# Values and copy-out for two graphs at once, flips in halves, the low half of h on VectorE, a new order

### Which function is being tuned?

```python
B, N, D, H = 128, 128, 256, 8                      # x: (B, N, D), adj: (B, N, N) int32
# layer 0
q, k, v = (x @ Wq + bq), (x @ Wk + bk), (x @ Wv + bv)          # split into 8 heads of 32
scores = q @ k.T / sqrt(32); scores = where(adj == 0, -inf, scores)
h = softmax(scores) @ v                             # per head, heads joined
x = layernorm((h @ Wo + bo) + x) * gamma + beta
# layer 1, on that x
nx = layernorm(x) * ln1_g + ln1_b
q, k, v = nx @ wq + bq, nx @ wk + bk, nx @ wv + bv
bias = where(adj > 0, 0.1 * adj * adj, -inf)
out = softmax(q @ k.T / sqrt(32) + bias) @ v
x1 = x + (out @ wo + bo)
n2 = layernorm(x1) * ln2_g + ln2_b
return x1 + gelu(n2 @ w1 + b1) @ w2 + b2            # exact gelu, 1024 hidden
```

### What does the change do?

`values` makes the products of two graphs (half = 0 or 1) into all 512 columns of its bank, and `out_hi` and `out_lo` copy out both graphs in one operation. `flip` is called for one half of the heads at a time. `split_h`, which makes the low part of the hidden layer, moves from GpSimd to VectorE. The bodies of the four engines and the list of jobs have a new order; part of each body is moved from the start of one iteration to the end of the one before or the other way round, which the indices show. The four bodies below are those of TensorE, ScalarE, VectorE and GpSimd, in this order, with their new lines; the old ones stand in the kernel above.

```diff
@@ -31,11 +31,11 @@
...
 JOBS = [
...
+    ("MLP2", 0, 3), ("QKV0", 4, 0), ("MLP2", 1, 3), ("QKV0", 5, 0), ("T1", 0, 1), ("WO1", 0, 2), ("T1", 1, 1),
+    ("WO1", 1, 2), ("QKV1", 0, 1), ("QKV1", 1, 1), ("QKV1", 2, 1), ("QKV1", 3, 1), ("QKV1", 4, 1), ("QKV1", 5, 1),
+    ("T2", 0, 2), ("T2", 1, 2), ("MLP1", 0, 2), ("MLP1", 1, 2), ("MLP1", 2, 2), ("MLP1", 3, 2), ("MLP1", 4, 2),
+    ("MLP1", 5, 2), ("MLP1", 6, 2), ("MLP1", 7, 2), ("WO0", 0, 0), ("WO0", 1, 0), ("QKV0", 0, -1), ("QKV0", 1, -1),
+    ("QKV0", 2, -1), ("QKV0", 3, -1),
 ]
...
-def earlier(l, b, g, k):
+def earlier(l, b, g, k, n=G):
 
 
     while True:
         g -= k
         while g < 0:
-            g += G
+            g += n
...
-            def flip(l, b, g):
-                if exists(b):
-                    before = earlier(l, b, g, 1)
-                    for c in (0, 1):
-                        pe.wait_ge(norm_done[l], 2 * slot(b, g) + c + 1)
-                        if before:
-                            pe.wait_ge((pt_a, pt_b)[c][before[0]], slot(*before[1:]) + 1)
-                        for j in range(HC):
-                            last = nc.tensor.transpose(ps_t[c][:, j * N:(j + 1) * N],
-                                                       pm[:, g % 2, c * HC + j, :], ident[:, :])
-                        last.then_inc(pt_full[l], 1)
-
-            def values(l, b, g):
-                if exists(b):
-                    n = slot(b, g)
-                    if g == 0:
-                        taken(pe, b, f"QKV{l}", 5)
-                    need(pe, pt_a[l], n + 1)
-                    need(pe, pt_b[l], n + 1)
+            def flip(l, b, g, c):
+                if exists(b):
+                    pe.wait_ge(norm_done[l], 2 * slot(b, g) + c + 1)
                     before = earlier(l, b, g, 1)
                     if before:
-                        pe.wait_ge(ot_lo[before[0]], slot(*before[1:]) + 1)
-                    for h in range(H):
-                        j = h % HC
-                        last = mm(ps_o[j * HD:(j + 1) * HD, (h // HC) * N:(h // HC + 1) * N],
-                                  v[l][:, g, h * HD:(h + 1) * HD], pt[:, g % 2, place(h), :], start=True, stop=True)
+                        pe.wait_ge((pt_a, pt_b)[c][before[0]], slot(*before[1:]) + 1)
+                    for j in range(HC):
+                        last = nc.tensor.transpose(ps_t[c][:, j * N:(j + 1) * N],
+                                                   pm[:, g % 2, c * HC + j, :], ident[:, :])
+                    last.then_inc(pt_full[l], 1)
+
+            def values(l, b, half):
+                if exists(b):
+                    if half == 0:
+                        taken(pe, b, f"QKV{l}", 5)
+                    before = earlier(l, b, half, 1, 2)
+                    if before:
+                        pe.wait_ge(ot_lo[before[0]], 2 * before[1] + before[2] + 1)
+                    for g in (2 * half, 2 * half + 1):
+                        pe.wait_ge(pt_a[l], slot(b, g) + 1)
+                        pe.wait_ge(pt_b[l], slot(b, g) + 1)
+                        for h in range(H):
+                            j, at = h % HC, (h // HC) * 2 * N + g % 2 * N
+                            last = mm(ps_o[j * HD:(j + 1) * HD, at:at + N],
+                                      v[l][:, g, h * HD:(h + 1) * HD], pt[:, g % 2, place(h), :], start=True, stop=True)
                     last.then_inc(pv_done[l], 1)
 
...
-                    pe.wait_ge(ot_lo[l], slot(b, 2 * j + 1) + 1)
+                    pe.wait_ge(ot_lo[l], 2 * b + j + 1)
...
             def body(i):
+                mlp_down(i - 3, 0); flip(Y, i - 2, 1, 0); flip(Y, i - 2, 1, 1); qkv(X, i, 4); scores(Y, i - 2, 3)
+                values(Y, i - 2, 0); mlp_down(i - 3, 1); mlp_down(i - 3, 2); flip(Y, i - 2, 2, 0)
+                flip(Y, i - 2, 2, 1); scores(X, i, 0); mlp_down(i - 3, 3); qkv(X, i, 5); flip(Y, i - 2, 3, 0)
+                flip(Y, i - 2, 3, 1); scores(X, i, 1); flip_rows("T1", i - 1, 0); out_proj(Y, i - 2, 0)
+                flip_rows("T1", i - 1, 1); values(Y, i - 2, 1); flip(X, i, 0, 0); flip(X, i, 0, 1); scores(X, i, 2)
+                out_proj(Y, i - 2, 1); qkv(Y, i - 1, 0); qkv(Y, i - 1, 1); qkv(Y, i - 1, 2); flip(X, i, 1, 0)
+                flip(X, i, 1, 1); qkv(Y, i - 1, 3); scores(X, i, 3); values(X, i, 0); flip(X, i, 2, 0)
+                qkv(Y, i - 1, 4); flip(X, i, 2, 1); qkv(Y, i - 1, 5); flip_rows("T2", i - 2, 0)
+                flip_rows("T2", i - 2, 1); scores(Y, i - 1, 0); flip(X, i, 3, 0); mlp_up(i - 2, 0); mlp_up(i - 2, 1)
+                flip(X, i, 3, 1); scores(Y, i - 1, 1); values(X, i, 1); mlp_up(i - 2, 2); mlp_up(i - 2, 3)
                 mlp_up(i - 2, 4); mlp_up(i - 2, 5); mlp_up(i - 2, 6); mlp_up(i - 2, 7); out_proj(X, i, 0)
+                out_proj(X, i, 1); flip(Y, i - 1, 0, 0); flip(Y, i - 1, 0, 1); qkv(X, i + 1, 0); qkv(X, i + 1, 1)
+                qkv(X, i + 1, 2); scores(Y, i - 1, 2); qkv(X, i + 1, 3)
...
-            def out_hi(l, b, g):
-                if exists(b):
-                    sc.wait_ge(pv_done[l], slot(b, g) + 1)
-                    nc.scalar.activation(ot[0][:, :, g * N:(g + 1) * N],
-                                         ps_o[:, 0:C * N].rearrange("p (c q) -> p c q", c=C),
+            def out_hi(l, b, half):
+                if exists(b):
+                    sc.wait_ge(pv_done[l], 2 * b + half + 1)
+                    nc.scalar.activation(ot[0][:, :, 2 * half * N:2 * (half + 1) * N],
+                                         ps_o[:, :].rearrange("p (c t) -> p c t", c=C),
                                          ACT.Copy).then_inc(ot_hi[l], 1)
 
...
             def body(i):
+                qk_hi_out(Y, i - 2, 1); qk_hi_out(Y, i - 2, 2); copy_pt(X, i - 1, 1); qk_hi_out(Y, i - 2, 3)
+                exp(X, i - 1, 3, 0); exp(X, i - 1, 3, 1); copy_pt(X, i - 1, 2); hi("T2", i - 3, 0); hi("T2", i - 3, 1)
+                out_hi(X, i - 1, 0); copy_pt(X, i - 1, 3); exp(Y, i - 2, 0, 0); exp(Y, i - 2, 0, 1); gelu(i - 3, 0)
+                gelu(i - 3, 1); gelu(i - 3, 2); gelu(i - 3, 3); gelu(i - 3, 4); out_hi(X, i - 1, 1); gelu(i - 3, 5)
+                gelu(i - 3, 6); x_hi(i, 0); x_hi(i, 1); gelu(i - 3, 7); exp(Y, i - 2, 1, 0); qk_hi_out(X, i, 0)
+                qk_hi_out(X, i, 1); exp(Y, i - 2, 1, 1); qk_hi_out(X, i, 2); copy_pt(Y, i - 2, 0); qk_hi_out(X, i, 3)
+                exp(Y, i - 2, 2, 0); copy_pt(Y, i - 2, 1); exp(Y, i - 2, 2, 1); out_hi(Y, i - 2, 0)
+                exp(Y, i - 2, 3, 0); exp(Y, i - 2, 3, 1); copy_pt(Y, i - 2, 2); exp(X, i, 0, 0); exp(X, i, 0, 1)
+                copy_pt(Y, i - 2, 3); hi("T1", i - 1, 0); exp(X, i, 1, 0); hi("T1", i - 1, 1); out_hi(Y, i - 2, 1)
+                exp(X, i, 1, 1); copy_pt(X, i, 0); exp(X, i, 2, 0); qk_hi_out(Y, i - 1, 0); exp(X, i, 2, 1)
...
-            def out_lo(l, b, g):
-                if exists(b):
-                    dve.wait_ge(ot_hi[l], slot(b, g) + 1)
-                    cols_g = slice(g * N, (g + 1) * N)
-                    tt(ot[1][:, :, cols_g], ps_o[:, 0:C * N].rearrange("p (c q) -> p c q", c=C),
-                       ot[0][:, :, cols_g].bitcast(F32), ALU.subtract).then_inc(ot_lo[l], 1)
+            def out_lo(l, b, half):
+                if exists(b):
+                    dve.wait_ge(ot_hi[l], 2 * b + half + 1)
+                    cols_h = slice(2 * half * N, 2 * (half + 1) * N)
+                    tt(ot[1][:, :, cols_h], ps_o[:, :].rearrange("p (c t) -> p c t", c=C),
+                       ot[0][:, :, cols_h].bitcast(F32), ALU.subtract).then_inc(ot_lo[l], 1)
...
+            def split_h(b, m):
+                if exists(b):
+                    dve.wait_ge(h_hi, FC * b + m + 1)
+                    taken(dve, b, "MLP1", m)
+                    tt(hh[1][:, m, :], hf[:, m % 2, :], hh[0][:, m, :].bitcast(F32),
+                       ALU.subtract).then_inc(h_lo, 1)
+
             def body(i):
+                recip(X, i - 1, 2); qk_lo(Y, i - 2, 1); copy_pt(X, i - 1, 1); qk_lo(Y, i - 2, 2)
+                mask_scores(X, i - 1, 3, 0); mask_scores(X, i - 1, 3, 1); qk_lo(Y, i - 2, 3); norm_rows(2, i - 3)
+                v_out(Y, i - 2, 0); recip(X, i - 1, 3); v_out(Y, i - 2, 1); lo("T2", i - 3, 0); lo("T2", i - 3, 1)
+                mask_scores(Y, i - 2, 0, 0); copy_pt(X, i - 1, 2); mask_scores(Y, i - 2, 0, 1); out_lo(X, i - 1, 0)
+                copy_pt(X, i - 1, 3); mask0(i); mask_scores(Y, i - 2, 1, 0); mask_scores(Y, i - 2, 1, 1)
+                split_h(i - 3, 0); recip(Y, i - 2, 0); split_h(i - 3, 1); split_h(i - 3, 2); split_h(i - 3, 3)
+                split_h(i - 3, 4); out_lo(X, i - 1, 1); split_h(i - 3, 5); split_h(i - 3, 6); x_lo(i, 0); x_lo(i, 1)
+                residual("WO0", i - 1, 0); residual("WO0", i - 1, 1); norm_stats(0, i - 1); qk_lo(X, i, 0)
+                qk_lo(X, i, 1); split_h(i - 3, 7); recip(Y, i - 2, 1); copy_pt(Y, i - 2, 0); norm_rows(0, i - 1)
```

(53 more changed lines are left out.)

### What did one profiled run look like?

One profiled execution on the slowest core, in us unless ns is written; L12 is line 12 of the kernel. 1 busy time (PEld: TensorE's weight loads), 2 busy tenths in 40 slices (PEclk: granted clock), 3 DMA queues, 4 the chain that ended last, 5 costly groups with the idle time before them and its releaser, 6 DMA issues.

```text
span 2339.7 us, 58882 instructions
## 1 busy us (share of the span) xinstructions
PE 2217.5 (95%) x19008; PEld 1906.6 (81%) x19008; DVE 1867.4 (80%) x7045; ACT 1848.4 (79%) x5902; POOL 1619.8 (69%) x1165
## 2 busy tenths in 40 slices
PE   6789999999999999999999999999999999999987
PEld 5678888888888888888888888888888888888776
DVE  5798888888888789887889888889888879888741
ACT  4678889878888888888888888888888978888862
POOL 2567787667777677777677777676778676778742
PEclk7899999999999999999999999999999999999998
DMA  4001101101100101100101110101110101100000
GB/s 124 28 28 37 33 15 37 36 27 36 31 20 29 36 27 36 31 23 26 36 27 36 31 31 19 36 27 36 33 35 13 36 27 36 36 31 5 24 10 18
DMA packets 80767, 72.78 MB, mean 31 GB/s; under 512 B 3008, under 2 KB 72256, under 8 KB 80704
## 3 DMA queue, kind: packets, MB, share of 16 engines
q1 hardware_dynamic: 80704, 71.98, 10.1%
HBM read 55.20 MB, written 16.78 MB: 31 GB/s over the span
## 4 chain that ended last, share of the span: by engine, by line
PE 89%; DVE 4%; issue 4%; POOL 2%; ACT 1%; DMA 0%; DVEq 0%; POOLq 0%; SPq 0%; ACTq 0%
PE ps_j L414 62%; PE ps_s L374 10%; PE ps_t L390 8%; PE ps_o L406 6%; PE ps_j L425 3%; DVE pm L718 1%; DVE actl L748 1%; POOL pm L863 1%; ACT pm L531 0%; POOL hl L916 0%; PE ps_o L344 0%; POOL kp1l L871 0%; DVE stats L799 0%; DMA pm<-in_wv 0%; ACT kp0h L573 0%
## 5 line engine op out<-in xcount | busy, mean ns | idle before, releaser
L531 ACT ACTIVATE pm<-pm,nmax 128x128 f32<-128x128 f32 x2048 | 795.6, 398 | 81.0 <-DVE nmax L718 76.7
L863 POOL TENSOR_TENSOR pm<-pm,rinv 128x512 f32<-128x512 f32 x512 | 544.3, 1081 | 431.9 <-DVE rinv L729 431.8
L718 DVE CUSTOM_DVE_ANT_0 pm<-ps_s,m 128x128 f32<-128x128 f32 x2048 | 464.7, 284 | 58.0 <-PE ps_s L374 49.1
L531 ACT ACTIVATION_READ_ACCUMULATOR pm<-pm,nmax 128x1 f32 x2048 | 400.8, 196 | 0.0
L916 POOL TENSOR_TENSOR hl<-hf,hh 128x512 fp32r<-128x512 f32 x256 | 343.2, 1344 | 40.7 <-ACT hf L608 28.8
L390 PE MATMUL ps_t<-ident,pm 128*128 128x128 f32 x2048 | 275.7, 278 | 21.5 <-POOL pm L863 21.2
L414 PE MATMUL ps_j<-w2h,hh 128*128 128x256 f32 x1024 | 292.3, 285 | 2.8 <-POOL hl L916 2.8
L414 PE MATMUL ps_j<-w2h,hl 128*128 128x256 f32 x1024 | 288.3, 282 | 0.0
L414 PE MATMUL ps_j<-w2l,hh 128*128 128x256 f32 x1024 | 288.3, 282 | 0.0
L545 ACT ACTIVATE oth<-ps_o 128x256 fp32r<-128x256 f32 x256 | 98.8, 386 | 225.4 <-PE ps_o L406 225.2
L390 PEld LDWEIGHTS ps_t<-ident,pm 128*128 128x128 f32 x2048 | 231.3, 142 | 42.8 <-POOL pm L863 30.8
(11 more groups left out here) (148 smaller groups left out, 6726.8 us busy)
## 6 DMA issues: line engine op xcount, KB each, us to landing
xTr<-in_xT SPq DMA_DIRECT2D x32, 512.0 KB, 3.6
xy<-in_x SPq DMA_DIRECT2D x32, 512.0 KB, 4.0
out<-x SPq DMA_DIRECT2D x32, 512.0 KB, 2.9
m<-in_adj SPq DMA_DIRECT2D x32, 256.0 KB, 2.8
a<-in_adj SPq DMA_DIRECT2D x32, 256.0 KB, 4.2
r<-in_wo SPq DMA_DIRECT2D x2, 256.0 KB, 6.5
x<-in_w SPq DMA_DIRECT2D x1, 512.0 KB, 9.0
v<-in_w SPq DMA_DIRECT2D x1, 512.0 KB, 7.5
```

What stands on the lines that cost most here:

```text
L531: last = nc.scalar.activation(pm[:, g % 2, h, :], pm[:, g % 2, h, :], ACT.Exp, bias=nmax[:, g % 2, h:h + 1], scale=-1.0, accum_out=rsum[:, ...
L718: last = nc.vector.tensor_tensor_reduce(out=pm[:, g % 2, h, :], in0=ps_s[c][:, j * N:(j + 1) * N], in1=m[:, g, :], scale=1.0, scalar=3e38, ...
L863: tt(pm[:, g % 2, hs, :], pm[:, g % 2, hs, :], rinv[:, g % 2, hs].rearrange("p (h a) -> p h a", a=1).to_broadcast([P, HC, N]), ALU.mult).t ...
```

### How long did it take before?

| | before |
|---|---|
| time, median of 3 runs | 2339.82 us (2336.93 to 2341.52) |
| time of the profiled execution | 2341.47 us |
| its span in the trace | 2339.7 us |
| TensorE matmul busy | 2217.5 us (95%), 19008 matmuls |
| TensorE weight loads busy | 1906.6 us (81%) |
| VectorE busy | 1867.4 us (80%) |
| ScalarE busy | 1848.4 us (79%) |
| GpSimd busy | 1619.8 us (69%) |
| mean granted TensorE clock | 0.980 |
| chain of waits that ended last | TensorE 89%, VectorE 4%, issue 4%, GpSimd 2%, ScalarE 1% |

### Did it help?

Run time went down by 1.6%.

| | before | after |
|---|---|---|
| time, median | 2340.43 us (2336.93 to 2341.52, 4 runs) | 2301.66 us (2300.46 to 2303.0, 4 runs) |
| ratio to before, 95% interval | | 0.9837 (0.982 to 0.9854) |
| profiled execution, its span | 2341.47 us, 2339.7 us | 2303.0 us, 2301.2 us |
| TensorE busy, rest of the span | 2217.5, 122.2 us | 2200.5, 100.7 us |
| one iteration in the steady part, median | 69.6 us | 68.65 us |

The account below looks back on a forecast made before the run. The prediction took TensorE to bound the kernel where the change acts; removing the gap gave 2340 - 45 = 2295 us, with merged products and halved flips counted as zero. Range 2264 to 2342 us.

Parts of the forecast that it names:

- TensorE bounds, and what can be won is its idle time: Steady loop iteration: TensorE busy 68.18 of 70 us, its work unchanged in kind and number; only 1.8 us idle can be won.
- The gap goes, 45 us: Value products start 1.55 us late once per iteration; putting the copy ahead of the mask removes this, 45.0 us over the span.
- Merged products and halved flips counted as zero: On TensorE, fewer copies out and switches may give tenths of a microsecond per iteration, halved flips add switches; counted as zero.
- VectorE gets 6.7 to 10.0 us more per iteration, and has little slack: Eight 128x512 subtractions per iteration come from GpSimd, adding 6.7 to 10.0 us to VectorE's 58.5: 65 to 68.5 of 70.
- The way to the other side: VectorE reaches 68.5 us, as much as TensorE; waiting on each other lengthens iterations by 1.5 us, about 2388 us; slower: 0.21.

### Why the prediction came out right in sum, and what it missed

The main cause of the shorter time is one gap per iteration on TensorE. In the kernel before, the value products of one graph started 1.55 us late, because VectorE's copy of their operand stood in its order behind a mask operation that took 2.46 us beside GpSimd's work. Moving that copy ahead of the mask in the otherwise unchanged kernel took the time from 2342.2 to 2292.5 us, with the later waits of the steady part unchanged. The change also removes this gap, and reached 2301.66 us from 2340.4 us.

The gap also came with a lower clock at times. In the profiled execution of the kernel before, TensorE's granted clock fell from its upper to its lower level (2.4 to 1.2 GHz) at 518, 798, 1078 and 1914 us, each time within 1 us after the late products had started. These four iterations took 71.1 us instead of about 69.6, 6 us in all. With the copy moved alone, and in the changed kernel, the clock stayed at the upper level from 200 to 2150 us of the profiled execution. That is about the difference between the 45 us of gaps and the 50 us by which the time fell with the copy moved.

Point by point:

- *TensorE bounds, and what can be won is its idle time.* Half right. TensorE's idle time fell from 122.2 to 100.7 us, 21.5 us, and its busy time from 2217.5 to 2200.5 us, 17 us more: the busy time of the same 19008 matmuls could shrink too. Some 8 us of the 17 are the clock, as an estimate: TensorE worked for 75.5 us at the lower level before and for 58.5 us after, and 128x512 products follow each other there every 0.43 us instead of every 0.23 us.
- *The gap goes, 45 us.* Right in size: with the copy moved alone the time fell by 50 us, and the wait is absent from the changed kernel. But the reason given for the change, that the copy stands ahead of the mask, isn't what does it there. With the mask put first again, the changed kernel took 2301.04 us. In the new order VectorE waits for the transposition at that place, and the mask takes 0.42 us, since GpSimd's addition has ended; it fits into the wait.
- *Merged products and halved flips counted as zero.* This step failed. With the two graphs' products pulled apart again the changed kernel took 2334.9 us, 33 us more: 21.7 us of TensorE's busy time, most of the rest longer waits. The flips took 8.40 us of TensorE's time per iteration before and 8.78 us after, 12 us over 32 iterations on the other side. And in this order the halves are no detail: with two of them made whole at the later place the changed kernel took 2406.9 us, 105 us more, because ScalarE's copy and the gelu behind it then come late and TensorE waits up to 2.4 us at a time for a bank. These 105 us are no gain over the kernel before, which had whole flips in another order.
- *VectorE gets 6.7 to 10.0 us more per iteration, and has little slack.* The work that came is 8 x 1.131 = 9.0 us, inside the range; but others of VectorE's operations got shorter, the mask operation alone by 1.8 us per iteration, so that it stands at 64.4 of 70 us, just under the forecast 65 to 68.5. It doesn't set the pace by its sum. The price came in one place: TensorE waits 0.94 us per iteration for the last norm's rows, which take 3.22 us on VectorE, in part beside GpSimd's padding of the keys. The prediction had no term for it. With two of the four row operations left out, the wait fell to 0.29 us and the time to 2280.9 us.
- *The way to the other side: a full VectorE makes an iteration 1.5 us longer, 2388 us in all.* It didn't come, but the order is fragile: with the subtractions back on GpSimd the changed kernel took 2495.9 us.

That the sum came out near, 2295 against 2301.66 us, is in part luck, since terms that it left out nearly cancel: some 33 us of merged products on one side; on the other a new wait of 21 us as measured, of 30 us if all of it counts (32 x 0.94), and some 12 us of halved flips.

Of the 38.5 us between the two profiled executions, 31.7 us lie between the first and the last transposition of the last norm's rows, the 6 us of lower clock among them. The other 6.8 us lie ahead of the first and behind the last; which part of the change brings them is open.

Against the swap alone, which leaves an iteration of 68.16 us, the rest of the change costs 0.49 us per iteration in the steady part and 9 us in all.

### What carries over to other kernels?

When the busiest engine is at 97%, look for the wait that recurs once per iteration and ask what stood ahead of its releaser in that engine's order; here one swap of two neighbours was worth more than a new order. When the profile names no releaser ("issue"), the other engines' timeline up to the moment of the start can: here the copy ended 0.10 us before the products began. Where a change moves work and order together, a part's worth depends on the order around it: putting the copy behind the mask again cost nothing in the new order, where taking it out of there had brought 50 us in the old one. So a part has to be measured inside the new order and not only in the old one.

### What did the hardware show that was not expected?

VectorE's operations on operands in SBUF changed their length with what GpSimd did at the time. The mask operation took 0.416 us on average in the kernel after, where no GpSimd operation ran beside it, and 2.25 us before. There, in the steady part, it ended 0.28 us after GpSimd's addition; with the copy moved ahead of it, it started later, took 1.88 us and again ended 0.28 us after that addition. Of the 256 subtractions that came to VectorE, 162 met no GpSimd operation and took 0.68 us on average, and 94 did and took 1.90 us. Of the four equal row operations, the second ran beside a GpSimd operation of 1.94 us, took 1.978 us and ended 0.15 us after it; the last two, after it, took 0.40 us each. So it is single operations that are held up, until GpSimd's own operation ends. The Trainium skill, on the page "SBUF — State Buffer", in "Who interferes with whom", says that VectorE contends with GpSimd for a shared pair of ports when it is in a two-port mode, and that whoever issues first has the pair for the whole instruction while the other blocks; a VectorE instruction with two inputs in SBUF contends with a GpSimd instruction that reads SBUF. The traces agree: the mask operation took 0.416 us alone and 2.46 us when GpSimd's addition had started 0.20 us earlier. Which mode it ran in, no run here shows.

Cutting a run of value products in two by other matmuls cost 0.17 us of TensorE's busy time for each cut. The Trainium skill's page "TensorEngine Tiling (Array Packing)", under "Key Properties", says that a change of tiling mode drains TensorE; the value products run in tiles of 128x32 and their neighbours do not, so the number agrees with it, though no run here tells the drain from other costs of a switch.
